# Up products of two experts divided at row tiles, expert outputs weighed in another order, and the final sums and queues of an eight-expert layer rearranged

## The chip, the cores and the metric

The kernel runs on one core of one Trainium2 chip. The metric is the device time of one execution in microseconds; before the change the median of three runs is 286.31 us (286.28 to 287.2).

## What is computed

A selective scan over 8 sequences of 256 tokens with 128 features, then a layer of eight experts (the reference, cut to the part that the change touches):

```python
# x: 2048 tokens x 128, after the scan and its residual; h = layernorm(x)
probs = softmax(h @ router_weight.T); topk_probs, selected = top_k(probs, 2)
# each expert takes at most capacity = 640 of its tokens, those of largest weight first
pre  = einsum('ech,edh->ecd', expert_inputs, ff_pre_act_weight)    # 8 x 640 x 512
gate = einsum('ech,edh->ecd', expert_inputs, gate_weight)
expert_out = einsum('ecd,ehd->ech', pre * silu(gate), ff_post_act_weight)   # 8 x 640 x 128
out[token] += expert_out[slot] * kept_weight[slot]                 # two experts a token
return x + out
```

## The kernel before

All engines run streams of their own, written out by hand, and meet at semaphores. Up to about 158 us lie the scan and the router; neither is touched. Then the experts e = 0 to 7 follow (the text calls them experts 1 to 8).

**Rows in.** A table of each expert's tokens is made by 16 small matmuls (`table`, L1540) from 16 one-hot matrices that VectorE writes (`one_hot`, L778) and their columns (`columns`, L782, L784). VectorE turns it into row numbers (`gather_rows`, L794 to L797; `scatter_rows`, L805 to L809), GpSimd gathers 5 tiles of 128 rows (`gathers`, L1264) up to three experts ahead (LEAD). TensorE turns the tiles (`turn`, L1554) into two PSUM banks, the first QA = 3 tiles in bank 4, the other two in bank 6. ScalarE copies each bank as the high part (`spread_tokens`, L1089), VectorE writes the rest as the low part (`tokens_low`, L816). The weights are divided the same way (`weights_high`, L1081, `weights_low`, L822).

**Up products.** Expert e has 8 units: two halves of HALF = 320 of the 640 columns, four units of 128 hidden rows in each. A unit is twice three F32R matmuls (`three`, L1561 to L1563), gate and up. ScalarE applies Silu (`gates`, L1099) and VectorE multiplies (L840). There are two PSUM buffers for each, so a unit waits for the readers of the unit two before it.

**Output.** `down` (L1582) makes five row tiles of 128, each of 4 f32 products (two passes each), into banks 5 and 6. TensorE's order for an expert is: up, tiles 1 and 2, `turn` of the next expert, tiles 3 and 4, the table of expert e + 3 (for e = 0 ahead of tiles 3 and 4), tile 5. In expert 1 the first half runs after the turns of tiles 1 to 3, each behind 8 clock-keeping matmuls (`keep_clock`, L1330), and the turns of tiles 4 and 5 and a table stand between the halves. In expert 8 (`last_expert`) tiles 1 and 2 come behind the sixth unit, the others behind all hidden values, in five banks of their own.

**Rows out.** ScalarE scales each tile by its token weights (`weigh`, L1118, one behind each of the first five Silus of the next expert; `weigh_last`, L1129), and GpSimd scatters it (`scatters`, L1273) into one of three planes in HBM: a token's first and second choice have a plane each, expert 8 a third. SP loads planes 1 and 2 into `bbc` and `cbc` when experts 5 to 7 have been scattered (L474), and the last plane in four pieces when expert 8 has (L480). VectorE adds the residual (L881), plane 2 (L884) and the pieces (L888), and SP stores each piece (L483).

The order of the last expert's gates and weighings, which is of use below:

```python
                    if e and un < NQ:
                        weigh(e - 1, un)
                    if last and un == 2 * FC - 2:
                        weigh_last(e, range(2))
```

## Time and profile before

| | |
|---|---|
| median of three runs | 286.31 us |
| the profiled execution | 287.6 us, span 285.8 us, mean granted TensorE clock 0.936 |
| TensorE busy | 239.8 us (84%) |
| VectorE busy | 232.2 us (81%) |
| ScalarE busy | 126.3 us (44%) |
| GpSimd busy | 194.1 us (68%) |
| chain that ended last | TensorE 41%, VectorE 29%, issue 12%, GpSimd 9%, DMA 4%, ScalarE 2% |
| bytes moved by DMA | 28.37 MB, 99 GB/s over the span |

The span runs from the first to the last instruction; the execution's own time is 1.8 us longer. "Busy" is the union of an engine's instructions. Times in the rows below count from the span's start. L12 is line 12 of the kernel before; PE is TensorE, PEld its weight loads, DVE VectorE, ACT ScalarE, POOL GpSimd, SP the engine that issues most DMAs (SPq: its queue of instructions). A name after `<-` in brackets is what ended the idle time before an instruction. Matmuls are pipelined, so the distance of their starts, not their length, is what one costs.

### The profile page before, as it was taken

The page shows a single profiled execution, that of the slowest core. Times are in us where ns is not written, and L with a number is a line of the kernel's source. Part 1 is how long each engine was busy: PE and PEld are TensorE (multiplying, and loading weights), DVE is VectorE, ACT ScalarE, POOL GpSimd, SP SyncE. Part 2 cuts the span into 40 slices and gives each one's busy share as a digit, 9 for nine tenths or more (in the row PEclk, how much of TensorE's full clock was granted, in tenths as well). Part 3 has the DMA queues.
Part 4 walks back from the last instruction along what each step waited for, and adds up shares of the span by engine and source line. Part 5 has one row for each costly group of instructions (what it writes and reads, how often), then busy time and mean ns, then how long its engine had stood idle before and what let it go on. Part 6 is the DMA issues. An engine that isn't in the chain of part 4 may idle for free.

```text
span 285.8 us, 4443 instructions
## 1 busy us (share of the span) xinstructions
PE 239.8 (84%) x1467; PEld 165.1 (58%) x1467; DVE 232.2 (81%) x566; ACT 126.3 (44%) x270; POOL 194.1 (68%) x174
## 2 busy tenths in 40 slices
PE   6997979979996878797918988999999999999800
PEld 4642224315333323341715778899999999999700
DVE  3999999999999999998878877587878874555163
ACT  4585447727763655360220023364553736455300
POOL 2499998997799878897200477576777777744620
PEclk9999899987999999888977999999999999999965
DMA  7175380147014800110170022334242524310467
GB/s 208 52 175 195 73 213 8 33 111 224 2 22 105 243 0 0 37 37 0 39 256 2 22 55 48 87 119 141 65 156 57 160 72 145 88 37 22 136 256 268
DMA packets 23255, 28.37 MB, mean 99 GB/s; under 512 B 2816, under 2 KB 15296, under 8 KB 22848
## 3 DMA queue, kind: packets, MB, share of 16 engines
q1 hardware_dynamic: 20160, 22.64, 26.8%
q0 software_dynamic: 2560, 5.25, 6.8%
q10 hardware_dynamic: 512, 0.19, 0.3%
q8 instruction: 12, 0.20, 0.3%
q14 instruction: 11, 0.09, 0.1%
HBM read 14.97 MB, written 8.91 MB: 84 GB/s over the span
## 4 chain that ended last, share of the span: by engine, by line
PE 41%; DVE 29%; issue 12%; POOL 9%; DMA 4%; ACT 2%; SPq 0%; DVEq 0%; ACTq 0%; POOLq 0%
PE psum L1582 12%; DVE ring L561 10%; DVE ring L552 9%; PE psum L1561 6%; PE psum L1562 6%; PE psum L1563 6%; POOL ring L1224 4%; PE psum L1330 3%; DVE ring L778 2%; PE psum L1540 2%; POOL xn L1165 2%; PE psum L1396 2%; DMA wdt_s<-in_wdt 2%; DMA xn<-planes 1%; PE psum L1554 1%
## 5 line engine op out<-in xcount | busy, mean ns | idle before, releaser
L1224 POOL TENSOR_TENSOR ring<-ring,cbc 128x1024 f32<-128x1024 f32 x31 | 73.5, 2378 | 8.4 <-DVE ring L561 8.3
L561 DVE TENSOR_TENSOR_SCAN ring<-psum,ring 128x1024 f32<-128x1024 f32 x32 | 72.9, 2280 | 0.0
L1264 POOL DMA_INDIRECT ring<-rows,gid x40 | 38.4, 961 | 35.0 <-DVE gid L797 22.6
L982 ACT ACTIVATE psum<-psum,nega 128x510 f32<-128x510 f32 x64 | 39.5, 656 | 42.7 <-PE psum L1356 41.6
L1356 PE MATMUL psum<-stack,sel_r 128*128 128x512 f32 x116 | 47.2, 487 | 11.9 <-DVE ring L561 9.1
L1273 POOL DMA_INDIRECT planes<-ring,sid x40 | 40.3, 1008 | 19.3 <-issue 10.9
L840 DVE TENSOR_TENSOR ring<-psum,ring 128x320 f32<-128x320 f32 x64 | 31.4, 491 | 23.2 <-ACT ring L1099 18.4
L1356 PEld LDWEIGHTS psum<-stack,sel_r 128*128 128x128 f32 x116 | 20.1, 198 | 49.8 <-DVE ring L561 30.5
L1099 ACT ACTIVATE ring<-psum 128x320 f32<-128x320 f32 x64 | 28.1, 438 | 42.7 <-PE psum L1563 42.7
L1561 PE MATMUL psum<-parts,win_p 128*128 128x320 f32 x128 | 41.0, 320 | 2.0 <-DVE parts L816 2.0
L1396 PE MATMUL psum<-ring,cst 128*32 128x512 f32 x128 | 38.8, 665 | 3.2 <-POOL ring L1224 3.0
L552 DVE TENSOR_TENSOR ring<-psum,bbc 128x512 f32<-128x512 f32 x64 | 40.6, 676 | 0.9 <-PE psum L1356 0.5
L1582 PE MATMUL psum<-w_s,ring 128*128 128x128 f32 x320 | 39.6, 277 | 1.1 <-DVE ring L840 1.1
L1562 PE MATMUL psum<-parts,win_p 128*128 128x320 f32 x128 | 39.6, 309 | 0.0
L1563 PE MATMUL psum<-parts,win_p 128*128 128x320 f32 x128 | 39.6, 309 | 0.0
L1582 PEld LDWEIGHTS psum<-w_s,ring 128*128 128x128 f32 x320 | 37.6, 192 | 1.5 <-DVE ring L840 1.3
L1330 PE MATMUL psum<-zero 128*128 128x256 bf16 x187 | 24.6, 293 | 3.4 <-DVE fullest L684 2.4
L1561 PEld LDWEIGHTS psum<-parts,win_p 128*128 128x128 f32 x128 | 24.0, 187 | 2.8 <-issue 1.5
L778 DVE TENSOR_SCALAR ring<-iota_b,r 128x128 bf16<-128x128 bf16 x128 | 24.9, 268 | 0.0
L1562 PEld LDWEIGHTS psum<-parts,win_p 128*128 128x128 f32 x128 | 24.1, 188 | 0.0
L1563 PEld LDWEIGHTS psum<-parts,win_p 128*128 128x128 f32 x128 | 24.0, 188 | 0.0
L1330 PEld LDWEIGHTS psum<-zero 128*128 128x128 bf16 x187 | 19.3, 105 | 7.6 <-issue 3.2
(174 smaller groups left out, 281.7 us busy)
## 6 DMA issues: line engine op xcount, KB each, us to landing
stack<-parts SPq DMA_DIRECT2D x16, 256.0 KB, 3.8
planes<-zero SPq DMA_DIRECT2D x3, 1024.0 KB, 6.8
win_s<-in_wg SPq DMA_DIRECT2D x8, 256.0 KB, 3.8
win_s<-in_w SPq DMA_DIRECT2D x8, 256.0 KB, 4.8
w_s<-in_w SPq DMA_DIRECT2D x8, 256.0 KB, 2.8
xt<-in_x SPq DMA_DIRECT2D x4, 256.0 KB, 4.5
out<-xt SPq DMA_DIRECT2D x4, 256.0 KB, 4.5
rows<-xn SPq DMA_DIRECT2D x4, 256.0 KB, 2.8
```

The source lines that it names most:

```text
L552: v.tensor_tensor(uu[:, vv % RING, k, :], bank(SPREAD_X + k), bbc[:, bass.ts(c, CH)], ALU.mult).then_inc(s_input, 1)
L561: v.tensor_tensor_scan(hh[:, s].rearrange("p a b -> p (a b)"), decays(c, vv), uu[:, s].rearrange("p a b -> p (a b)"), 0.0, ALU.mult, ALU.a ...
L982: a.activation(at, at, ACT.Exp, scale=nega[:, g:g + 1]).then_inc(s_decay, 1)
L1224: g.tensor_tensor(hc[:, s], hh[:, s], cb, ALU.mult).then_inc(s_product, 1)
L1273: g.indirect_dma_start(out=planes, out_offset=bass.IndirectOffsetOnAxis(ap=sid[:, b, q:q + 1], axis=0), in_=ye[:, b, q, :], in_offset=None ...
L1330: mm(bank(at, 2 * D), z[:, 0:P], z, start=True, stop=True)
L1356: return mm(to, sel, stack[:, grp // 8, kind, c % 2 * CH:(c % 2 + 1) * CH], start=True, stop=True)
L1396: ins = mm(psum[rows_of, YB, :], wred[:, o:o + QUAD], hc[:, s, k, :], start=False, stop=(sub == QUAD - GD))
L1561: mm(out_, win_p[:, b, 0, k, fs], xe_p[:, b, 0, cs], start=True, stop=False)
L1562: mm(out_, win_p[:, b, 0, k, fs], xe_p[:, b, 1, cs], start=False, stop=False)
L1563: return mm(out_, win_p[:, b, 1, k, fs], xe_p[:, b, 0, cs], start=False, stop=True)
L1582: ins = mm(place, hT[:, b, f, q * P:(q + 1) * P], w2_s[:, b, f, :], start=(f == 0), stop=(f == FC - 1))
```

## The change

- Expert 1's tokens are turned and spread as 2 + 3 tiles and not 3 + 2, and its up products are divided 256 + 384; expert 8's are divided 384 + 256. The others keep 320 + 320 (and 3 + 2 tiles). VectorE writes expert 1's first low part behind the ninth one-hot matrix of expert 3, not behind the sixteenth.
- In expert 1 the table of expert 4 comes behind row tiles 3 and 4 on TensorE, and its gather ids on VectorE behind the low parts of expert 2's tokens.
- Expert 7's first two row tiles are put in bank 7 and weighed right behind its gates, ahead of the spread of expert 8's tokens; the other three are weighed behind that spread, ahead of expert 8's gates. A new semaphore tells of the first two.
- Expert 8's first two tiles are weighed behind the sixth Silu, not the seventh, and its third output tile is made before TensorE waits for the last hidden values.
- VectorE's final sums wait until GpSimd has issued the last scatter.
- Pieces 2 and 4 of the last plane are loaded and stored by ScalarE's queue, 1 and 3 by SP's.

```diff
@@ -39,6 +39,7 @@
 PIECES = 4
+EARLY_TILES = 2
 RANK = 64
@@ -59,8 +60,9 @@
 NQ = CAP // P
-QA = 3
-HALF = CAP // 2
+FIRST_TILES = (2,) + (3,) * (E - 1)
+FIRST_COLUMNS = (2 * P,) + (CAP // 2,) * (E - 2) + (3 * P,)
+WIDEST = 3 * P
 EPS_LN = 1e-05
@@ -370,10 +374,26 @@
         out_flat = out.rearrange("(p j) d -> p (j d)", p=P)
+        last_plane = planes[(PLANES - 1) * T:PLANES * T, :].rearrange("(p j) d -> p (j d)", p=P)
         def piece(a, k):
             return a[:, k * (T // PIECES):(k + 1) * (T // PIECES)]
+        def half_of(e, k):
+            a = FIRST_COLUMNS[e]
+            return slice(0, a) if k == 0 else slice(a, CAP)
+        def part_of(e, k):
+            a = FIRST_TILES[e] * P
+            return slice(0, a) if k == 0 else slice(a, CAP)
+        def down_place(e, q):
+            at = 7 if e == E - 2 and q < EARLY_TILES else 5 + q // 4
+            return psum[:, at, (q % 4) * P:(q % 4 + 1) * P]
         def landed(e):
@@ -475,10 +495,9 @@
             sp.wait_ge(s_scattered[(E - 1) % LEAD], landed(E - 1))
-            last_plane = planes[(PLANES - 1) * T:PLANES * T, :].rearrange("(p j) d -> p (j d)", p=P)
-            for k in range(PIECES):
+            for k in range(0, PIECES, 2):
                 nc.sync.dma_start(piece(xn_flat, k), piece(last_plane, k)).then_inc(s_last_plane_loaded[k], 16)
-            for k in range(PIECES):
+            for k in range(0, PIECES, 2):
                 sp.wait_ge(s_summed_up, 3 + k)
@@ -811,9 +830,9 @@
             def tokens_low(e, b, parts_=(0, 1)):
                 for k in parts_:
-                    w, bk, o = ((QA * P, 4, 0), (CAP - QA * P, 6, QA * P))[k]
+                    cs = part_of(e, k)
                     dve.wait_ge(s_xe, 2 * e + k + 1)
-                    v.tensor_tensor(xe_p[:, b, 1, o:o + w], bank(bk, w), xe_p[:, b, 0, o:o + w].bitcast(F32),
+                    v.tensor_tensor(xe_p[:, b, 1, cs], bank(4 + 2 * k, cs.stop - cs.start), xe_p[:, b, 0, cs].bitcast(F32),
                                     ALU.subtract).then_inc(s_xe_low, 1)
             def weights_low(e, b, k):
@@ -837,22 +856,21 @@
                         dve.wait_ge(s_down, e - 1)
-                    v.tensor_tensor(hT[:, b, f, half * HALF:(half + 1) * HALF], psum[:, un % 2, 0:HALF],
-                                    sg[:, un % 2, :], ALU.mult).then_inc(s_hidden, 1)
+                    cs = half_of(e, half)
+                    w = cs.stop - cs.start
+                    v.tensor_tensor(hT[:, b, f, cs], psum[:, un % 2, 0:w], sg[:, un % 2, 0:w], ALU.mult).then_inc(s_hidden, 1)
                     if new < E:
...
                     columns(new)
-                if e == 0:
-                    gather_rows(new)
                 if e + 1 < E:
...
                             weights_low(e + 1, 1 - b, k)
-                if e and new < E:
+                if new < E:
                     gather_rows(new)
@@ -866,8 +884,8 @@
                         ins.then_inc(s_first_one_hot, 1)
-                if e == LEAD - 1:
-                    tokens_low(0, 0, (0,))
+                    if e == LEAD - 1 and j == 8:
+                        tokens_low(0, 0, (0,))
                 if e:
@@ -877,6 +895,7 @@
             dve.wait_ge(s_base_loaded, 16)
+            dve.wait_ge(s_all_issued, 1)
             dve.wait_ge(s_plane_loaded[0], 16)
@@ -1082,11 +1101,11 @@
             def spread_tokens(e, b, parts_=(0, 1)):
                 for k in parts_:
-                    w, bk, o = ((QA * P, 4, 0), (CAP - QA * P, 6, QA * P))[k]
+                    cs = part_of(e, k)
                     if k == 0 and e > 1:
...
                     act.wait_ge(s_rows_turned, 2 * e + k + 1)
-                    a.activation(xe_p[:, b, 0, o:o + w], bank(bk, w), ACT.Copy).then_inc(s_xe, 1)
+                    a.activation(xe_p[:, b, 0, cs], bank(4 + 2 * k, cs.stop - cs.start), ACT.Copy).then_inc(s_xe, 1)
             def gates(e):
@@ -1096,12 +1115,14 @@
                         act.wait_ge(s_hidden, g - 1)
-                    a.activation(sg[:, un % 2, :], psum[:, 2 + un % 2, 0:HALF], ACT.Silu).then_inc(s_silu, 1)
+                    cs = half_of(e, un // FC)
+                    w = cs.stop - cs.start
+                    a.activation(sg[:, un % 2, 0:w], psum[:, 2 + un % 2, 0:w], ACT.Silu).then_inc(s_silu, 1)
                     if e == 0 and un == FC - 1:
                         spread_tokens(0, 0, (1,))
-                    if e and un < NQ:
+                    if e and not last and un < NQ:
                         weigh(e - 1, un)
-                    if last and un == 2 * FC - 2:
+                    if last and un == 2 * FC - 3:
                         weigh_last(e, range(2))
@@ -1112,11 +1133,13 @@
                     act.wait_ge(s_scatter_ids, 2 * e + 2)
-                    act.wait_ge(s_down, e + 1)
                     if e >= LEAD:
                         act.wait_ge(s_scattered[b], landed(e - LEAD))
-                a.activation(ye[:, b, q, :], psum[:, 5 + q // 4, (q % 4) * P:(q % 4 + 1) * P], ACT.Copy,
-                             scale=kw[:, b, q:q + 1]).then_inc(s_weighed, 1)
+                if e == E - 2 and q < EARLY_TILES:
+                    act.wait_ge(s_first_down, 1)
+                elif q in (0, EARLY_TILES):
+                    act.wait_ge(s_down, e + 1)
+                a.activation(ye[:, b, q, :], down_place(e, q), ACT.Copy, scale=kw[:, b, q:q + 1]).then_inc(s_weighed, 1)
             def weigh_last(e, tiles):
@@ -1132,9 +1155,22 @@
                 gates(e)
+                if e == E - 2:
+                    for q in range(EARLY_TILES):
+                        weigh(e, q)
                 if e + 1 < E:
                     spread_tokens(e + 1, 1 - e % 2)
+                if e == E - 2:
+                    for q in range(EARLY_TILES, NQ):
+                        weigh(e, q)
             weigh_last(E - 1, range(2, NQ))
+            act.wait_ge(s_scattered[(E - 1) % LEAD], landed(E - 1))
+            for k in range(1, PIECES, 2):
+                nc.scalar.dma_start(piece(xn_flat, k), piece(last_plane, k)).then_inc(s_last_plane_loaded[k], 16)
+            for k in range(1, PIECES, 2):
+                act.wait_ge(s_summed_up, 3 + k)
+                nc.scalar.dma_start(piece(out_flat, k), piece(bbc, k)).then_inc(s_result_stored, 16)
@@ -1281,6 +1317,7 @@
                 scatters(e)
+            pool.sem_inc(s_all_issued, 1)
@@ -1543,16 +1580,18 @@
             def turn(e, tiles=range(NQ)):
                 b = e % LEAD
+                qa = FIRST_TILES[e]
                 for q in tiles:
-                    if e == 0 and q < QA:
+                    if e == 0 and q < qa:
                         keep_clock(WARM["gathered"])
...
                         pe.wait_ge(s_xe_low, 2 * e)
-                    if q == QA and e > 1:
+                    if q == qa and e > 1:
                         pe.wait_ge(s_weighed, NQ * (e - 1))
-                    ins = t.transpose(psum[:, 4 + 2 * (q // QA), (q % QA) * P:(q % QA + 1) * P], gx[:, b, q, :], ident)
-                    if q in (QA - 1, NQ - 1):
+                    ins = t.transpose(psum[:, 4 + 2 * (q >= qa), (q - qa * (q >= qa)) * P:(q - qa * (q >= qa) + 1) * P],
+                                      gx[:, b, q, :], ident)
+                    if q in (qa - 1, NQ - 1):
                         ins.then_inc(s_rows_turned, 1)
             def three(out_, w_col, b, k, cs):
@@ -1571,11 +1610,12 @@
                         pe.wait_ge(s_silu, g - 1)
-                    cs = slice(half * HALF, (half + 1) * HALF)
-                    three(psum[:, 2 + un % 2, 0:HALF], f, b, 0, cs)
+                    cs = half_of(e, half)
+                    w = cs.stop - cs.start
+                    three(psum[:, 2 + un % 2, 0:w], f, b, 0, cs)
                     if above_zero(g - 1):
                         pe.wait_ge(s_hidden, g - 1)
-                    three(psum[:, un % 2, 0:HALF], f, b, 1, cs).then_inc(s_up, 1)
+                    three(psum[:, un % 2, 0:w], f, b, 1, cs).then_inc(s_up, 1)
             def down_tile(b, q, place):
@@ -1590,25 +1630,25 @@
                 for q in tiles:
-                    ins = down_tile(b, q, psum[:, 5 + q // 4, (q % 4) * P:(q % 4 + 1) * P])
+                    ins = down_tile(b, q, down_place(e, q))
                 return ins
             def expert(e):
...
                 if e == 0:
-                    turn(0, range(QA))
+                    turn(0, range(FIRST_TILES[0]))
                     up(0, 0, range(FC))
-                    turn(0, range(QA, NQ))
+                    turn(0, range(FIRST_TILES[0], NQ))
                     table(LEAD - 1)
...
                     up(e, b, range(2 * FC))
-                down(e, b, range(0, 2))
+                ins = down(e, b, range(0, EARLY_TILES))
+                if e == E - 2:
+                    ins.then_inc(s_first_down, 1)
                 turn(e + 1)
-                if e == 0:
-                    table(e + LEAD)
                 down(e, b, range(2, 4))
-                if 0 < e < E - LEAD:
+                if e + LEAD < E:
                     table(e + LEAD)
@@ -1622,8 +1662,9 @@
                 up(e, b, range(FC + 2, 2 * FC))
+                down_tile(b, 2, bank(LAST_BANK[2], P)).then_inc(s_down_tile, 1)
                 pe.wait_ge(s_hidden, (e + 1) * 2 * FC)
-                for q in range(2, NQ):
+                for q in range(3, NQ):
                     down_tile(b, q, bank(LAST_BANK[q], P)).then_inc(s_down_tile, 1)
```

## Rows read from the trace of the kernel before

**Rows 1.** Timeline of expert 1: start, length, engine, line, operation, count, idle before.

```profile
164.33 2.69 DVE L778 TENSOR_SCALAR ring<-iota_b,r 128x128 bf16<-128x128 bf16 x16
...
165.29 0.27 PE L1554 MATMUL psum<-cst,ring 128*128 128x128 f32 x1
...
167.81 0.39 PE L1561 MATMUL psum<-parts,win_p 128*128 128x320 f32 x1 [1.26 <-DVE parts L816]
...
172.96 0.41 PE L1561 MATMUL psum<-parts,win_p 128*128 128x320 f32 x1 [0.77 <-DVE parts L816]
...
179.74 0.57 PE L1540 MATMUL psum<-rq,ring 128*128 128x25 bf16 x16 [0.49 <-DVE rq L784]
...
182.90 0.39 PE L1561 MATMUL psum<-parts,win_p 128*128 128x320 f32 x1
```

**Rows 2.** The chain that ended last, in order of time: start, length, what.

```profile
268.28 2.96 PE psum L1582 x24
...
271.26 0.38 ACT ring L1129
...
272.93 3.58 DMA planes<-ring,sid
...
277.83 4.17 DMA xn<-planes
...
282.02 0.69 DVE bbc L888
```

**Rows 3.** Timeline of TensorE alone: F32R products of 512 and of 320 columns.

```profile
18.06 0.39 PE L1354 MATMUL psum<-parts,sel_r 64*128 64x512 f32 x1
18.29 0.39 PE L1355 MATMUL psum<-parts,sel_r 64*128 64x512 f32 x1
...
183.13 0.31 PE L1562 MATMUL psum<-parts,win_p 128*128 128x320 f32 x1
...
189.84 0.31 PE L1562 MATMUL psum<-parts,win_p 128*128 128x320 f32 x1
```

**Rows 4.** Both forms of two lines, min/median/max ns, inside 245 to 268.

```profile
L1089 ACT ACTIVATE parts<-psum x2: 377/434/492, 255.2 to 255.6; 128x384 fp32r<-128x384 f32 x1, 128x256 fp32r<-128x256 f32 x1
L816 DVE TENSOR_TENSOR parts<-psum,parts x2: 415/486/557, 255.8 to 256.2; 128x384 fp32r<-128x384 f32 x1, 128x256 fp32r<-128x256 f32 x1
```

**Rows 5.** Timeline of GpSimd's issues, and a weighing of ScalarE ahead of one.

```profile
196.09 0.99 POOL L1264 DMA_INDIRECT ring<-rows,gid  x1 [1.59 <-DVE gid L797]
...
259.42 0.36 ACT L1118 ACTIVATE ring<-psum,kw 128x128 f32<-128x128 f32 x1
...
260.53 0.97 POOL L1273 DMA_INDIRECT planes<-ring,sid  x1 [6.17 <-ACT ring L1118]
...
265.63 0.97 POOL L1273 DMA_INDIRECT planes<-ring,sid  x1 [0.30 <-issue]
```

**Rows 6.** Timeline between expert 7 and expert 8.

```profile
255.23 0.77 ACT L1089 ACTIVATE parts<-psum 128x384 fp32r<-128x384 f32 x2 [1.22 <-PE psum L1554]
...
256.56 1.28 DVE L822 TENSOR_TENSOR win_p<-win_s,win_p 128x512 fp32r<-128x512 f32 x2
...
257.90 0.41 PE L1561 MATMUL psum<-parts,win_p 128*128 128x320 f32 x1
```

**Rows 7.** Timeline of SP's queue at the end.

```profile
267.96 0.33 SPq L474 DMA_DIRECT2D bbc<-planes  x1
...
276.52 1.74 SPq L480 DMA_DIRECT2D xn<-planes  x4
```

**Rows 8.** The scatters' line, issues from 180 to 267.

```profile
DMA to landing us min/median/max: 2.2/2.2/3.4
```

**Rows 9.** Timeline of VectorE's final sums.

```profile
273.15 2.29 DVE L881 TENSOR_TENSOR bbc<-bbc,xt 128x2048 f32<-128x2048 f32 x1 [4.93 <-DMA bbc<-planes]
276.19 2.29 DVE L884 TENSOR_TENSOR bbc<-bbc,cbc 128x2048 f32<-128x2048 f32 x1 [0.74 <-DMA cbc<-planes]
279.75 1.29 DVE L888 TENSOR_TENSOR bbc<-bbc,xn 128x512 f32<-128x512 f32 x2 [1.27 <-DMA xn<-planes]
```

4 lines of the change are left out of this document (3 added, 1 removed).

## The prediction

> **What bounds the kernel now.** I first read the chain that ended last, in order of time, then the stretches that the change touches, one engine at a time. From the first weight product of expert 2 (e = 1 in the code) to the last of expert 8 the chain is TensorE with no gap worth naming, so whatever moves TensorE's start there moves everything behind it. Expert 1 is different: TensorE waits for low parts and for the one-hot columns [rows 1]. The last 27 us are a relay [rows 2]: the output products of expert 8, its last weighing on ScalarE at 271.26, the last scatter at 272.93, 3.58 us until it has landed, four loads of the last plane, and the final addition at 282.02. DMA and VectorE, not TensorE, set those last 10 us. The profiled execution took 287.6 us with a span of 285.8; the runs' median is 286.31, so I work a difference in the span and take it from 286.31.
>
> **Prices of narrower and wider products.** The up products are F32R. At 320 columns one follows the other in (189.84 - 183.13) / 45 = 0.149 us; at 512 columns in 0.23 us [rows 3]. A straight line through the two gives 0.42 ns per column: 0.122 us at 256, 0.176 at 384. A unit (six products) then takes 0.73 and 1.06 us, in place of 0.89 for 320. The pair sums to the same, so the division as such is free for TensorE. For ScalarE's spread and VectorE's low part I take 0.38 and 0.41 us at 256 columns, 0.49 and 0.56 at 384 [rows 4]; Silu and the product with it I take at 0.44 and 0.49 for 320, with 0.06 us less or more for 64 columns. No row shows F32R products of 256 columns. The lower bound of their cost is the line, the upper one, as long as they stay one-pass products, is no gain over 320 (0.149): 24 x 0.027 = 0.65 us in each of the two experts, most of it hidden in expert 1 by the stall below.
>
> **Expert 1.** The first half now needs two turned tiles, not three. Tile 2 of the gathered rows is turned at 165.29, and before the third stand 8 clock-keeping matmuls and the turn, 0.98 us; these go off the path. Spread and low part of 256 columns save another 0.26. VectorE is free in time: the low part is now put behind the ninth of sixteen one-hot matrices (about 0.17 us each from 164.33, so 165.84), and the spread ends at 165.98. The first product moves from 167.81 [rows 1] to 166.57, 1.24 earlier. VectorE still does seven one-hot matrices, the columns and the scatter ids before the first Silu product, so that one ends at 169.2, and unit 3's second three products, due at 168.45, wait 0.8 for it. The half ends at 170.3. Three turns (0.33), the spread and low part of 384 columns: the second half starts at 172.0 in place of 172.96. In it VectorE sets the pace, four units of product plus four one-hot matrices, 1.06 us each now and 1.14 wider, so its columns end at 179.2, not 179.7. That matters no longer: the table of expert 4, for which TensorE stood still 0.49 us [rows 1], now comes behind the output products of row tiles 3 and 4 (1.78 us), which cover it. TensorE: units end 176.3, tiles 1 and 2 178.1, turns 178.65, tiles 3 and 4 180.4, table 180.8, tile 5 181.7. The first product of expert 2 starts at 181.8 in place of 182.90: **1.1 us gained**. Bounds: 1.24 if the stalls close, 0.6 if the later half is slower in VectorE than I count. Moved behind the token low parts, the gather ids of expert 4 come 0.7 us later than now; GpSimd starts those gathers later by that, but it idles 1.59 us before the next five [rows 5], and the rows are needed three experts on, so nothing is lost.
>
> **Experts 2 to 7** keep their sizes, and each of their releases is relative to TensorE; 1.1 us passes through. At the end of expert 7 ScalarE now weighs two tiles (0.26 us each, pipelined) before it spreads the tokens of expert 8. It can start when tile 2 is done, about 254.85, so the spread starts at 255.36 and not 255.23, and behind it VectorE's token low parts and weight low parts, which end at 257.84, 0.06 before the first product of expert 8 [rows 6]. There was no slack, so TensorE gets **0.1 us** of the 0.13 back as a wait. Bounds: 0 and 0.3 (two weighings at full length). Where the two tiles are put (bank 7, the table's) costs nothing: the last table was read in expert 5.
>
> **Expert 8.** Let U be its first product, now 257.90. Halves of 384 and 256 columns: four units 4.2 us; then the sixth unit waits for unit 4's hidden values, 0.2, as the wide Silu and product (1.27 behind the last of the unit) outlast the narrow unit; units 5 and 6 1.46, two output tiles 1.78, units 7 and 8 1.46: the up products end at U + 9.1 (now 9.17, with a 0.2 us wait for expert 7's last weighing, which goes). The third output tile needs only the first half and runs at once, 0.89, while the last Silu and product (0.38 + 0.41 and three hand-overs) end 1.05 behind. Now all three tiles wait for them. The third is done at U + 10.0, the last weighing starts at U + 12.1 in place of U + 13.36 [rows 2, 6]. But GpSimd sets the pace: a scatter takes 0.97 + 0.30 us, and one that waited starts 0.75 behind its weighing (259.78 to 260.53) [rows 5]. Third scatter U + 11.3, fifth U + 13.84; now 272.93 - 257.90 = 15.03. **1.2 us gained**; 0.6 if the 256-column products cost 0.149, 1.4 at best. The first two scatters go at about 264.5 and 265.8 and leave GpSimd free in time. The three parts add to 1.1 - 0.1 + 1.2 = 2.2: last scatter at 270.7.
>
> **Landing.** Expert 7's last scatter was issued at 265.63 and had landed by 267.96, when SP went on, 2.33 us; expert 8's took 3.58 [rows 2, 5, 7], and 2.2 is the median of all earlier ones [rows 8]. Between them lies the load of the two other planes, 2 MB from 267.96 to 276.1. That load waits for expert 7's scatters. They were begun by weighings inside expert 8; the last three can now be weighed right behind expert 7's last product, from 257.0: scatters at 258.2, 259.5, 260.8, landed 263.1. The load then runs 263.1 to 271.3, and the last scatter's descriptors are ready at 271.7. It should land like expert 7's, **1.25 us gained**, with 0.4 us to spare; bounds 0 (still under the load) and 1.35. Landed: 273.0 in place of 276.5.
>
> **Final sums.** VectorE's two long sums (2.29 each, begun 273.15 and 276.19 when their planes came [rows 9]) now wait for the last issue: 270.7 + 0.97 + 0.35 = 272.0. They end at 276.7. Queued behind the wait are only these sums and the piece additions. The first piece of the last plane lands 3.2 us behind the scatter (279.75 - 276.5), so 276.3: the sums are late by 0.4, and the added wait costs that. Four additions at 0.65 end at 279.35; by the loads alone (5.5 from scatter to last piece, 4.17 from its issue [rows 2], plus 0.69) it would be 279.2. So both ends meet, and this stage takes **0.1** from the sum. SP issues the four loads within 1.74 us [rows 7], the last 1.31 behind the first (277.83 - 276.52); with two queues it comes one issue of about 0.45 behind, some 0.8 us sooner, but VectorE is by then the slower side, and paired pieces may land together: -0.3 to +0.3. The stores take over 3.09 us from the last addition to the span's end, unchanged.
>
> Of the scatters under the sums the trace has a case: the first sum began at 273.15, 0.22 us into the last scatter's issue, and that scatter was landed by 276.5 all the same [rows 2, 9]. The Trainium skill (SBUF — State Buffer, Who interferes with whom) says that a tensor_tensor with two SBUF inputs competes with GpSimd's reads but has no 2-port mode, while descriptor generation needs the write interface; the trace agrees, and by it the added wait protects nothing: without it the sum of this part would be better by up to 0.4. The Trainium skill (DMA: Bandwidth & Descriptors, Issuing engines are not separate DMA queues) says that a second issuing engine saves only issue time; by it the most that the second queue gives is the 0.8 above.
>
> **Sum.** 2.2 + 1.25 - 0.1 = 3.35 us: span 282.45, profiled execution 284.25, median 286.31 - 3.35 = 282.96.
>
> **Rivals.**
> (a) The loads still cover the last scatter. For it: 0.4 us of slack in 8, and the early scatters of expert 8 share their DMA. Against: two landings of 2.2 to 2.33 with nothing beside them. The landing's 1.25 goes: 284.2.
> (b) Expert 1 or expert 8 give half of what I count (VectorE's order, 256-column products no cheaper): 0.6 + 0.6 lost, 284.1.
> (c) The paired pieces land late or the queue of ScalarE is slow to begin: 0.6 lost behind the scatters, 283.6.
> (d) Slower: F32R products of 256 columns run at the rate of full f32 products. The f32 output products need 2.96 / 24 = 0.12 us for each 128-column pass, two passes a product [rows 2]; 256 columns would be 0.46 us, and 48 of them cost 48 x 0.34 = 16 us: 299. It decides from 3.35 / 48 = 0.07 us over my 0.122. Against: 64 columns more and 192 more are one-pass, on one line [rows 3].
> (e) The change doesn't do what it says (the last scatter isn't earlier, since GpSimd's pace holds it, and only the loads move): landing alone, 1.25, so 285.1.
>
> **How the numbers follow.** Forecast as summed, 0.45; (a) 0.15; (b) 0.15; (c) 0.1; (d) 0.04; (e) 0.06; the rest, 0.05, unnamed of either sign. The range takes in (a), (b), (c) and best ends of the bounds (1.24 at expert 1, 1.4 at expert 8, 0.3 at the loads: 282.2): 282.2 to 284.7. A difference under 0.3%, 0.86 us, can't be told from none: faster by more 0.91, within 0.04, slower 0.05.
>
> **What would show it.** Right: first F32R product near 166.6, the first of expert 2 near 181.8 with no wait before expert 4's table; first of expert 8 near 256.9 with a wait of some 0.1 on VectorE's low parts; planes' load issued near 263; last scatter near 270.7 and landed 2.3 later; VectorE without a gap from 272.0 to 279.35. Wrong: gaps between 256-column products over 0.15; a last scatter that lands over 3 us behind its issue; VectorE waiting for pieces.

## The result and the profile after

The changed kernel took 284.49 us (median of 16 runs, 284.1 to 286.42) against 286.36 (16 runs, 285.98 to 287.66) of the kernel before, run beside it. The ratio is 0.9935, 95% interval 0.9918 to 0.9952: 1.87 us faster. I had forecast 283.0, a gain of 3.35 us. The sign and the range hold; the size is 1.5 us short, and one step of the sum missed by that much, the landing of the last scatter.

The profiled execution took 284.33 us with a span of 282.4, 3.4 less than the 285.8 of before. Not all of that is the change. The first windows of both kernels show it (columns: stretch, length, busy time of each engine with its instructions, granted clock, DMA share, GB/s). Of before:

```profile
20.00:60.00 40.00, 33.71 (x118) 12.66 (x118) 39.28 (x40) 21.99 (x38) 38.80 (x29) 0.96 0.40 109
60.00:100.00 40.00, 36.33 (x132) 14.69 (x132) 40.00 (x48) 23.24 (x43) 34.89 (x25) 0.91 0.45 119
```

Of after:

```profile
20.00:60.00 40.00, 32.20 (x118) 12.33 (x118) 39.57 (x42) 21.77 (x38) 38.78 (x29) 1.00 0.39 108
60.00:100.00 40.00, 34.96 (x132) 14.31 (x133) 40.00 (x48) 23.22 (x43) 35.27 (x25) 0.96 0.46 119
```

TensorE had a granted clock of 0.96 and 0.91 there before, 1.00 and 0.96 after, in code that the change doesn't touch, and the one-hot matrices of expert 3 begin at 163.18 and not at 164.33 [rows 1]. 1.15 us of the 3.4 is that. The executions of both kernels fall into two clumps some 1.1 us apart (before: 285.98 to 286.52 and 287.20 to 287.66; changed: 284.10 to 284.54 and 285.30 to 285.43, with one of 286.42), and the profile of before is one of the upper clump, that of the changed kernel one of the lower. From these one-hot matrices to the end the span fell from 121.47 to 119.22, 2.25 us; the medians moved 1.87. I compare such distances below, not positions in the span. All landmarks are from the timelines, in us. "Issue" is GpSimd's work of making a scatter's descriptors, the list of moves that the DMA engines carry out; "last scatter's issue" is its start, and "landed" the issue of the loads that waited for the scatter.

```
stretch                                    before   after   gain   forecast
one-hots of expert 3 -> first of expert 2   18.57   17.45   1.12    1.1
-> first product of expert 8                75.00   75.14  -0.14   -0.1
-> last scatter's issue                     15.03   13.63   1.40    1.2
-> landed                                    3.59    3.86  -0.27    1.25
-> end of the last addition                  6.20    6.26  -0.06   -0.1
-> end of the span                           3.08    2.88   0.20    0
```

One line stands out: the landing is 1.52 us worse than forecast. The other lines together are 0.42 better, which leaves 2.25 for the 3.35. Expert 1, first (timeline of TensorE; start, length, engine, line, operation, count, idle before), which answers to [rows 1]:

```profile
165.44 0.36 PE L1600 MATMUL psum<-parts,win_p 128*128 128x256 f32 x1 [1.03 <-DVE parts L835]
165.64 0.28 PE L1601 MATMUL psum<-parts,win_p 128*128 128x256 f32 x1
...
166.83 0.28 PE L1602 MATMUL psum<-parts,win_p 128*128 128x256 f32 x1
...
168.03 0.38 PE L1600 MATMUL psum<-parts,win_p 128*128 128x256 f32 x1 [0.48 <-DVE ring L861]
...
170.88 0.45 PE L1600 MATMUL psum<-parts,win_p 128*128 128x384 f32 x1 [0.78 <-DVE parts L835]
171.16 0.34 PE L1601 MATMUL psum<-parts,win_p 128*128 128x384 f32 x1
...
175.04 0.34 PE L1602 MATMUL psum<-parts,win_p 128*128 128x384 f32 x1
...
179.33 0.56 PE L1577 MATMUL psum<-rq,ring 128*128 128x25 bf16 x16
...
180.63 0.40 PE L1600 MATMUL psum<-parts,win_p 128*128 128x320 f32 x1
```

The first product stands 2.26 us behind the first one-hot matrix (3.48 before). Products of 256 columns follow each other by (166.83 - 165.64) / 10 = 0.119 us, those of 384 by (175.04 - 171.16) / 22 = 0.176. The wait in the third unit for the first Silu product is there (0.48), and in front of the table of expert 4 there is none.

Between experts 7 and 8, answering to [rows 6]:

```profile
254.43 1.28 DVE L841 TENSOR_TENSOR win_p<-win_s,win_p 128x512 fp32r<-128x512 f32 x2
...
255.77 0.45 PE L1600 MATMUL psum<-parts,win_p 128*128 128x384 f32 x1
```

VectorE's weight low parts end at 255.71, and the product that needs them starts 0.06 behind: the wait of 0.14 that the early weighings cost. Now the end. The chain that ended last (start, length, what), for [rows 2]:

```profile
266.22 0.38 ACT ring L1152
...
266.86 0.97 POOL planes L1309
...
268.13 0.61 POOL planes L1309
...
268.80 0.60 POOLq L113
269.40 3.84 DMA planes<-ring,sid
...
273.26 3.67 DMA xn<-planes
...
277.02 1.90 DVE bbc L907 x3
```

The last scatter still needs 3.84 us from its issue to its landing, as if nothing had been done about it. The timeline of all engines says why; it answers to [rows 5, 7, 9]:

```profile
268.13 0.97 POOL L1309 DMA_INDIRECT planes<-ring,sid  x1 [0.30 <-ACT ring L1152]
268.82 2.29 DVE L900 TENSOR_TENSOR bbc<-bbc,xt 128x2048 f32<-128x2048 f32 x1 [2.66 <-POOLq L1320]
269.40 2.55 POOL L1309 DMA_INDIRECT planes<-ring,sid  x1 [0.30 <-issue]
271.22 2.29 DVE L903 TENSOR_TENSOR bbc<-bbc,cbc 128x2048 f32<-128x2048 f32 x1
273.26 0.79 SPq L499 DMA_DIRECT2D xn<-planes  x2
273.26 0.84 ACTq L1170 DMA_DIRECT2D xn<-planes  x2
277.02 2.50 DVE L907 TENSOR_TENSOR bbc<-bbc,xn 128x512 f32<-128x512 f32 x4 [3.51 <-DMA xn<-planes]
```

By the description of the change VectorE's final sums wait until the last scatter is issued. They don't: the first long sum begins at 268.82, while GpSimd is still at the fourth scatter. What it waited for is line 1320, `pool.sem_inc`, carried out by GpSimd's queue and not by the engine: the word came some 0.6 us before the last issue began and over 3 us before it ended. And the last scatter's issue takes 2.55 us, where the four of expert 8 before it take 0.97 each. It ends at 271.95, 0.84 us behind the end of the sum (271.11).

### The profile page after: what moved, and what is told of

Read it like the earlier page. It is cut to its first block, busy times and chain, and to the rows that moved or that the text cites. A ratio compares the mean times of both kernels' runs of the same rounds, so it can differ in the third digit from the quotient of the medians.

```text
span 282.4 us, 4428 instructions
## 1 busy us (share of the span) xinstructions
PE 235.0 (83%) x1459; PEld 164.0 (58%) x1459; DVE 231.8 (82%) x566; ACT 126.5 (45%) x270; POOL 195.6 (69%) x174
## 3 DMA queue, kind: packets, MB, share of 16 engines
q10 hardware_dynamic: 1088, 1.24, 1.3%
## 4 chain that ended last, share of the span: by engine, by line
PE 44%; DVE 23%; issue 12%; POOL 11%; DMA 6%; ACT 1%; DVEq 0%; ACTq 0%; POOLq 0%; SPq 0%
PE psum L1622 12%; DVE ring L571 8%; PE psum L1600 7%; DVE ring L580 7%; PE psum L1601 6%; PE psum L1602 6%; POOL ring L1260 5%; PE psum L1367 5%; POOL xn L1201 2%; DMA wdt_s<-in_wdt 2%; PE psum L1433 2%; PE psum L1577 2%; DMA stack<-parts 2%; PE psum L1592 1%; DMA planes<-ring,sid 1%
## 5 line engine op out<-in xcount | busy, mean ns | idle before, releaser
L1393 PE MATMUL psum<-stack,sel_r 128*128 128x512 f32 x116 | 45.5, 473 | 14.1 <-DVE ring L580 11.5
L1309 POOL DMA_INDIRECT planes<-ring,sid x40 | 42.0, 1049 | 17.4 <-issue 10.0
L861 DVE TENSOR_TENSOR ring<-psum,ring 128x320 f32<-128x320 f32 (+2 forms) x64 | 31.3, 491 | 21.7 <-ACT ring L1120 17.2
L1393 PEld LDWEIGHTS psum<-stack,sel_r 128*128 128x128 f32 x116 | 19.3, 190 | 49.9 <-DVE ring L580 33.9
L1120 ACT ACTIVATE ring<-psum 128x320 f32<-128x320 f32 (+2 forms) x64 | 28.1, 438 | 39.8 <-PE psum L1602 39.8
L1600 PE MATMUL psum<-parts,win_p 128*128 128x320 f32 (+2 forms) x128 | 41.2, 322 | 2.3 <-DVE parts L835 1.8
L1433 PE MATMUL psum<-ring,cst 128*32 128x512 f32 x128 | 36.1, 638 | 4.7 <-POOL ring L1260 4.7
L1601 PE MATMUL psum<-parts,win_p 128*128 128x320 f32 (+2 forms) x128 | 39.6, 309 | 0.0
L1602 PE MATMUL psum<-parts,win_p 128*128 128x320 f32 (+2 forms) x128 | 39.6, 309 | 0.0
```

What stands on the lines that cost most here:

```text
L1309: g.indirect_dma_start(out=planes, out_offset=bass.IndirectOffsetOnAxis(ap=sid[:, b, q:q + 1], axis=0), in_=ye[:, b, q, :], in_offset=None ...
L1393: return mm(to, sel, stack[:, grp // 8, kind, c % 2 * CH:(c % 2 + 1) * CH], start=True, stop=True)
L1433: ins = mm(psum[rows_of, YB, :], wred[:, o:o + QUAD], hc[:, s, k, :], start=False, stop=(sub == QUAD - GD))
L1600: mm(out_, win_p[:, b, 0, k, fs], xe_p[:, b, 0, cs], start=True, stop=False)
L1601: mm(out_, win_p[:, b, 0, k, fs], xe_p[:, b, 1, cs], start=False, stop=False)
L1602: return mm(out_, win_p[:, b, 1, k, fs], xe_p[:, b, 0, cs], start=False, stop=True)
```

## The experiments

My theory after the result: the long sum, once it is running, holds up the scatter's making of descriptors until the sum ends, and the early word lets it run. Rivals: the loads of the two other planes are still in the way (rival a of the forecast); the two queues for the last loads cost the time; or a part of the gain isn't there at all. The kernels ran in three groups, the kernel before beside each: fence to sums_behind_landing (before: 287.02), expert1_only to old_weighing (286.52), and the last with the three probes (286.51). The kernel before itself had medians from 286.36 to 287.02 in them, so a difference of medians or ratios between groups is rough by some 0.7 us, and there the sizes are taken from the traces. "The fence" is the edit of the first experiment; the kernels from fence_one_queue on keep it where the text says so.

```
kernel                 median us   ratio to before [95%]
changed kernel          284.49     0.9935 [0.9918, 0.9952]
fence                   282.77     0.9845 [0.9824, 0.9865]
no_wait                 285.63     0.9964 [0.9946, 0.9982]
fence_one_queue         283.37     0.9865 [0.9843, 0.9887]
sums_behind_landing     283.74     0.9885 [0.9864, 0.9907]
expert1_only            285.42     0.9955 [0.9938, 0.9971]
experts78_only          286.45     0.9994 [0.9970, 1.0017]
halves8                 283.72     0.9895 [0.9864, 0.9926]
old_weighing            285.62     0.9974 [0.9958, 0.9990]
fence_no_expert1        283.80     0.9898 [0.9863, 0.9933]
```

### fence: the word comes from GpSimd's engine

```diff
+        mark = sb("mark", [P, 1])
...
-            pool.sem_inc(s_all_issued, 1)
+            g.memset(mark[:], 0.0).then_inc(s_all_issued, 1)
```

> The changed kernel, but the word that all scatters are issued comes from a GpSimd instruction (a memset of one column behind the last scatter), so it can't come before that scatter's descriptors are made. Theory A, VectorE's first long sum began 0.58 us ahead of the last scatter's issue and held it: the last issue takes 0.97 us again and not 2.55, the scatter lands 2.3 us behind its start and not 3.84, the sums begin 1.3 us behind that start and end 6.0 behind it, the last addition ends 8.6 behind it in place of 10.1: 1.5 us faster than the changed kernel's 284.5, so 283.0. Theory B, the last issue was long for another reason (descriptors of the plane loads or of the scatters before it): it stays at 2.5 us, the sums begin 2.9 us behind its start, and the time is 284.5 or more.

Measured: 282.77 us, ratio 0.9845 [0.9824, 0.9865], its interval wholly below that of the changed kernel. Its slowest execution (283.19) is faster than the changed kernel's fastest (284.10). Timeline of all engines:

```profile
269.88 0.97 POOL L1310 DMA_INDIRECT planes<-ring,sid  x1 [0.30 <-issue]
270.85 0.11 POOL L1321 MEMSET mark<- 128x1 f32 x1
271.05 2.29 DVE L901 TENSOR_TENSOR bbc<-bbc,xt 128x2048 f32<-128x2048 f32 x1 [4.42 <-POOL mark L1321]
272.14 0.80 SPq L500 DMA_DIRECT2D xn<-planes  x2
...
273.45 2.29 DVE L904 TENSOR_TENSOR bbc<-bbc,cbc 128x2048 f32<-128x2048 f32 x1
275.90 2.50 DVE L908 TENSOR_TENSOR bbc<-bbc,xn 128x512 f32<-128x512 f32 x4 [0.16 <-DMA xn<-planes]
```

The memset of one column stands behind the last scatter on the engine, and its end is the word. Let S be the start of the last issue. The first sum begins at S + 1.17, not at S - 0.58 as in the changed kernel, 1.75 us later, and everything behind it ends sooner: the issue takes 0.97 again, the scatter has landed at S + 2.26, and the last addition ends at S + 8.52 (S + 10.12 in the changed kernel), 1.60 us sooner. The loads of the other planes stand as in the changed kernel (issued 8.15 us ahead of S here, 8.12 there), so rival (a) is out.

### no_wait: no word at all

```diff
-            dve.wait_ge(s_all_issued, 1)
...
-            pool.sem_inc(s_all_issued, 1)
```

> The changed kernel without VectorE's wait for the last issue. Theory A (a long sum with both inputs in SBUF that has begun holds up a scatter's issue): the first sum begins near 266.1 (times as in the changed kernel's trace), when plane 1 has landed, and holds the third scatter's issue (266.86) until 268.4; the second begins near 270.3 and holds the fourth or fifth; one or two issues of 2 to 3.2 us, the last scatter lands 1 to 2 us later than in the changed kernel: 285.5 to 286.5. Theory B (such a sum doesn't touch the issue): every issue takes 0.97, the last scatter lands near 271.7, the sums are done by 272.7 and only the pieces count: 282.9.

Measured: 285.63 us, ratio 0.9964. Timeline:

```profile
266.10 2.29 DVE L898 TENSOR_TENSOR bbc<-bbc,xt 128x2048 f32<-128x2048 f32 x1
266.82 2.42 POOL L1307 DMA_INDIRECT planes<-ring,sid  x1 [0.43 <-ACT ring L1150]
269.54 0.97 POOL L1307 DMA_INDIRECT planes<-ring,sid  x1 [0.30 <-issue]
269.93 2.29 DVE L901 TENSOR_TENSOR bbc<-bbc,cbc 128x2048 f32<-128x2048 f32 x1 [1.53 <-DMA cbc<-planes]
270.82 2.24 POOL L1307 DMA_INDIRECT planes<-ring,sid  x1 [0.30 <-issue]
```

Two sums, two held scatters. The issue of 266.82 ends at 269.24, 0.85 behind the first sum's end (268.39); that of 270.82 ends at 273.06, 0.84 behind the second's (272.22). The issue of 269.54 had begun 0.39 before the second sum: 0.97. So the early word, poor as it is, is worth something: it saves one of the two. From the first product of expert 8 to the end of the span this kernel takes 27.68 us, the changed one 26.63.

### fence_one_queue: both halves of the last loads and stores on SP

```diff
-            for k in range(0, PIECES, 2):
+            for k in range(PIECES):
...
-            act.wait_ge(s_scattered[(E - 1) % LEAD], landed(E - 1))
-            for k in range(1, PIECES, 2):
```

It keeps the fence; ScalarE's share of the loads and stores is dropped.

> As the run with the memset, but SP loads and stores all four pieces. Theory A (both queues feed the same DMA engines; a second saves only issue time, and pieces loaded in pairs land later each): the first piece lands 3.2 us behind its issue and not 3.7, the last addition ends 8.5 behind the last scatter's start: within 0.15 us of the run with two queues. Theory B, the second queue is worth the 0.8 us of issue time that it saves on the last piece: 0.5 to 0.8 us slower than with two queues.

Measured: 283.37, ratio 0.9865 [0.9843, 0.9887]; the intervals of this and of fence overlap. The medians differ by 0.60, which is what the second theory gave. But the two profiled executions differ by 0.77, and 0.61 of that lies ahead of expert 3's one-hot matrices (they begin at 164.24, in fence at 163.63), where the kernels are the same. Behind the last scatter the trace gives: the additions end at S + 8.39 with one queue and at S + 8.52 with two, but the span ends at S + 11.64 and S + 11.42. Pairs of loads issued together bring the first piece later (3.66 us behind the issue in the chain of fence, where 3.2 was the distance before), and the second queue gets back more in the stores (the span ends 3.25 us behind the last addition with one, 2.90 with two). In the traces it is worth about 0.2 us; whether the medians hold more than that is not shown.

### sums_behind_landing: the word is the landing

```diff
-            dve.wait_ge(s_all_issued, 1)
+            dve.wait_ge(s_scattered[(E - 1) % LEAD], landed(E - 1))
```

> The changed kernel with the sums behind the landing of the last scatter, not behind its issue. Theory A: the issue takes 0.97, landing 2.3 behind its start, sums from there, 4.65, additions 2.6: the last ends 9.7 behind the last scatter's start, 0.4 to 0.5 us faster than the changed kernel and 1.0 slower than the run with the memset. Theory B (the issue was long for another reason): landing 3.8 behind its start, sums to 8.5, additions to 11.1: 1 us slower than the changed kernel.

Measured: 283.74, ratio 0.9885 [0.9864, 0.9907]. The issue takes 0.97 here too and lands in 2.26 us, with no memset anywhere, so it is the sum's absence that frees it and not something that the memset does. Beside the changed kernel (284.49, another group) it is 0.75 us faster. But VectorE starts its 4.7 us of sums at the landing (271.67) and the additions end at S + 9.55: 1.03 us later than in fence, and 0.97 by the medians. Of the two places, the issue's end is the better one.

### expert1_only, experts78_only, fence_no_expert1: the parts alone

The first keeps only the division of expert 1, the second only the division of expert 8 and the early weighings of expert 7 (neither has the wait or the second queue), the third is fence without the division of expert 1. Of each edit only the constants are shown; the lines that go with them are undone too.

```diff
# expert1_only
-FIRST_COLUMNS = (2 * P,) + (CAP // 2,) * (E - 2) + (3 * P,)
+FIRST_COLUMNS = (2 * P,) + (CAP // 2,) * (E - 1)
...
# experts78_only, fence_no_expert1
-FIRST_TILES = (2,) + (3,) * (E - 1)
-FIRST_COLUMNS = (2 * P,) + (CAP // 2,) * (E - 2) + (3 * P,)
+FIRST_TILES = (3,) * E
+FIRST_COLUMNS = (CAP // 2,) + (CAP // 2,) * (E - 2) + (3 * P,)
```

> The kernel before with the change's part in expert 1 alone: tokens as 2 + 3 tiles, halves of 256 and 384 columns, the table of expert 4 behind output tiles 3 and 4. Theory: the first product of expert 2 comes 1.1 us earlier, measured from the first product of expert 1's old place behind the router, and all of it reaches the end, as every release behind it is relative to TensorE: 1.1 us faster than the kernel before. Rival: VectorE's wider halves and the later gathers give it back before expert 8: 0 to 0.4 us.

> The change in experts 7 and 8 alone (384 + 256 columns, third output tile sooner, weighings sooner), without expert 1's part, without the wait ahead of the long sums and with one queue. Theory A (a long sum holds the next scatter's issue): the plane loads now come 6 us sooner, both long sums begin between scatters, two issues take 2.2 to 2.4 us, the last scatter starts 15.1 us behind expert 8's first product, as before the change, and lands 3.5 behind that: no faster than the kernel before, within 0.3 us. Rival: the 1.4 us that this part gives ahead of the last scatter and the 1.25 of its landing both reach the end: 2 us or more faster than before.

> The run with the memset, with expert 1's part undone (3 + 2 tiles, 320 + 320 columns, the table of expert 4 ahead of output tiles 3 and 4). Theory, the parts add: 1.1 us slower than the run with the memset and 2.6 to 2.8 faster than the kernel before, as the last scatter lands 2.3 behind its start. Rival: without expert 1's part GpSimd or the plane loads come later and the landing is lost: 2.3 slower.

Measured: expert1_only 285.42, 1.1 us below its before (286.52), and its first product of expert 2 stands 17.44 us behind the one-hot matrices: the whole forecast of that part. experts78_only 286.45, which is no gain by the medians. Its profile is of an execution of 285.15 us, 1.3 below that median, and so it shows a part of the reason only. The last scatter is issued 13.65 us behind the first product of expert 8, 1.38 sooner than before, but it meets a running sum:

```profile
269.57 2.29 DVE L900 TENSOR_TENSOR bbc<-bbc,xt 128x2048 f32<-128x2048 f32 x1 [2.17 <-DMA bbc<-planes]
270.64 2.06 POOL L1302 DMA_INDIRECT planes<-ring,sid  x1 [0.30 <-issue]
```

In this kernel the load of the planes is issued 7.59 us behind expert 8's first product (10.06 before), and that brings the first sum forward to where it is running when the last scatter comes. The issue takes 2.06 us and ends 0.84 behind the sum's end at 271.86; the scatter lands 3.36 behind its start, not 2.26. From expert 8's first product to the end of the span the kernel takes 26.31 us: 1.59 less than before, and 1.42 more than fence_no_expert1 (24.89). I had expected two held issues and the last scatter at 15.1; this execution has one. Its planes' load came later than I had counted, as expert 7's last scatter, issued at 260.18 in 0.97 us, had landed only by 264.58, for a reason that I don't know. The ten executions range from 284.55 to 288.17; whether two scatters were held in others of them is not shown, and neither is my reading that the arrival of the planes decides which scatter is held.

With the fence and the second queue the same part brings 2.7 us (fence_no_expert1, 283.80 against 286.51). The 1.38 ahead of the last scatter is there in both traces, and the held issue took back 1.4 in one; the other 1.2 of the 2.65 us between their medians no trace shows. fence_no_expert1 is 1.03 us slower than fence (another group), which was expected as 1.1.

### halves8: expert 8 in 320 and 320 again

```diff
-FIRST_COLUMNS = (2 * P,) + (CAP // 2,) * (E - 2) + (3 * P,)
+FIRST_COLUMNS = (2 * P,) + (CAP // 2,) * (E - 1)
...
-                down_tile(b, 2, bank(LAST_BANK[2], P)).then_inc(s_down_tile, 1)
...
-                for q in range(3, NQ):
+                for q in range(2, NQ):
```

The fence is kept.

> The run with the memset, but expert 8 divided 320 + 320 again, so that the third output tile waits for the second half's hidden values. Theory: with all three tiles behind the last Silu and product the last scatter starts 14.9 us behind expert 8's first product and not 13.6: 1.3 us slower than the run with the memset, 284.1. Rival: the weighings in their new order alone set GpSimd's pace and the division is worth 0.3 us or less: 283.1.

Measured: 283.72, ratio 0.9895 [0.9864, 0.9926]. The median is 0.95 us over fence (another group; by the ratios it is 1.4), where I had expected 1.3. Its last scatter starts 14.54 us behind the first product of expert 8, 0.89 later than with 384 and 256, and GpSimd's timeline shows where:

```profile
268.65 0.97 POOL L1310 DMA_INDIRECT planes<-ring,sid  x1 [2.07 <-ACT ring L1153]
269.93 0.96 POOL L1310 DMA_INDIRECT planes<-ring,sid  x1 [0.30 <-issue]
271.20 0.97 POOL L1310 DMA_INDIRECT planes<-ring,sid  x1 [0.30 <-issue]
```

The third scatter waits 2.07 us for its tile, and the fourth and fifth follow it at the engine's own pace. With the third tile ready from the first half that wait is 0.42.

### old_weighing: expert 7's last weighings back inside expert 8

```diff
-                    if e and not last and un < NQ:
+                    if e and un < NQ:
...
-                if e == E - 2:
-                    for q in range(EARLY_TILES):
-                        weigh(e, q)
...
-                if e == E - 2:
-                    for q in range(EARLY_TILES, NQ):
-                        weigh(e, q)
```

The fence is kept.

> The run with the memset, but expert 7's five tiles are weighed inside expert 8's gates again, one behind each Silu. Theory: expert 7's scatters end 4.7 us later, so expert 8's first scatter starts 0.7 us later; the loads of the two planes run until behind the last scatter's issue, so that it lands 3.5 us behind its start and not 2.3; TensorE's wait of 0.1 ahead of expert 8 goes. 1.8 us slower than the run with the memset: 284.6. Rival: the plane loads don't touch the landing: 2.3 behind its start, and 0.6 us slower: 283.4.

Measured: 285.62, ratio 0.9974 [0.9958, 0.9990]. From expert 8's first product to the end of the span it takes 28.20 us, fence 25.07: 3.1 us more (2.85 by the medians, of two groups), where I had expected 1.8. Timeline:

```profile
269.82 0.97 POOL L1304 DMA_INDIRECT planes<-ring,sid  x1 [0.30 <-issue]
...
271.00 2.29 DVE L901 TENSOR_TENSOR bbc<-bbc,xt 128x2048 f32<-128x2048 f32 x1 [5.12 <-POOL mark L1315]
274.31 2.29 DVE L904 TENSOR_TENSOR bbc<-bbc,cbc 128x2048 f32<-128x2048 f32 x1 [1.02 <-DMA cbc<-planes]
274.62 0.80 SPq L500 DMA_DIRECT2D xn<-planes  x2
...
278.33 1.29 DVE L908 TENSOR_TENSOR bbc<-bbc,xn 128x512 f32<-128x512 f32 x2 [1.73 <-DMA xn<-planes]
```

Here the planes' load is issued at 265.76, which is 10.26 us behind expert 8's first product (5.50 in fence). The last issue takes 0.97, nothing holds it, and the scatter still lands only 4.80 us behind its start, over twice the 2.26. So the second way of delay that I had argued from, 2 MB of loads beside a scatter, is real, and larger than I had taken it: in the kernel before it cost 1.3 (3.58 against 2.3 [rows 2]). What it costs seems to go by when the load ends: the second sum starts as its plane lands, and the last scatter has landed 0.31 us behind that start here (274.62 and 274.31), 0.33 in the kernel before (276.52 and 276.19 [rows 7, 9]) and 0.35 in expert1_only. Three traces agree in this; no run moved the load alone. The second sum also waits 1.02 for its plane. And the wait of TensorE ahead of expert 8 is gone (75.01 us from expert 2's first product, 75.14 with the early weighings), which prices that at 0.13.

### The disputed cost by itself

Each kernel keeps the fence and adds one operation of VectorE that GpSimd's queue lets go at the early point. Its result is used by nothing; the sums then wait for the memset as in fence.

```diff
+            dve.wait_ge(s_early, 1)
# probe_two_sbuf
+            v.tensor_tensor(spare[:, 0:3 * CH], xt_flat[:, 0:3 * CH], xt_flat[:, CH:4 * CH], ALU.add)
# probe_psum
+            v.tensor_tensor(spare[:, 0:3 * CH], psum[:, 1:4, :].rearrange("p b n -> p (b n)"), xt_flat[:, 0:3 * CH], ALU.add)
# probe_copy
+            v.tensor_copy(spare[:], xt_flat)
...
+            pool.sem_inc(s_early, 1)
```

> The run with the memset, with one VectorE operation added, whose result nobody uses: 1536 columns, both inputs in SBUF, 1.7 us, released at the early word on which the changed kernel's first sum began, some 0.6 us ahead of the last scatter's issue. Theory (an operation with two SBUF inputs that has begun holds the issue, which then ends 0.84 behind it): the last issue takes 1.9 to 2.0 us. Rival (only the long sums, through something that they themselves wait for, hold it): 0.97.

> The same added operation, but its first input comes from PSUM, so that it has one SBUF input. Theory (two SBUF inputs hold the issue, one doesn't): the last issue takes 0.97. Rival (any long VectorE operation holds it): 1.9 to 2.0.

> The same place, with an f32 copy of 2048 columns from SBUF to SBUF. If it runs at twice the columns a cycle of a sum (about 1.1 us) and takes the second port for that, it ends 0.5 us behind the issue's start and the issue takes 1.3 to 1.4 us; if a copy never holds the issue, 0.97.

Timelines; both inputs in SBUF:

```profile
268.85 1.76 DVE L902 TENSOR_TENSOR spare<-xt 128x1536 f32<-128x1536 f32 x1 [2.67 <-POOLq L1325]
269.41 2.04 POOL L1314 DMA_INDIRECT planes<-ring,sid  x1 [0.30 <-issue]
```

one input in PSUM:

```profile
268.93 1.76 DVE L902 TENSOR_TENSOR spare<-psum,xt 128x1536 f32<-128x1536 f32 x1 [2.67 <-POOLq L1325]
269.50 0.97 POOL L1314 DMA_INDIRECT planes<-ring,sid  x1 [0.31 <-issue]
```

a copy from SBUF to SBUF:

```profile
268.70 1.29 DVE L902 COPY spare<-xt 128x2048 f32<-128x2048 f32 x1 [2.67 <-POOLq L1325]
269.26 1.55 POOL L1314 DMA_INDIRECT planes<-ring,sid  x1 [0.30 <-issue]
```

The two sums have the same size, the same lead of 0.56 to 0.57 us and the same length: with both inputs in SBUF the issue ends 0.84 behind the operation, with one in PSUM it isn't touched. The copy, with its one input in SBUF, holds it as well (end 270.81, the copy's 269.99); it ran 1.29 us where I had guessed 1.1, hence 1.55 and not 1.3 to 1.4. One run each, 283.59, 282.72 and 282.97 us: the order is that of the holds, the differences are too small for single runs, and the verdict rests on the issues' lengths.

## Why the prediction was right and where it was wrong

**Expert 1: right.** 1.12 us for the 1.1 forecast; the first product 1.22 earlier (forecast 1.24), the wait behind the one-hot matrices is there but 0.48 and not 0.8, the table no longer waited for. expert1_only shows it alone, 1.1 us.

**Early weighings of expert 7: right.** They cost TensorE 0.14 (forecast 0.1), and old_weighing takes it away.

**Prices of the products: right.** 0.119 us at 256 columns and 0.176 at 384, against 0.122 and 0.176 from the line through [rows 3]. Rival (d) falls with that.

**Expert 8: right in mechanism, 1.40 us for 1.2.** GpSimd's pace behind the third scatter sets the end, as counted; I had put the third scatter at U + 11.3, and it came at U + 11.09. Part of that is luck: the third tile was done at U + 10.43, not U + 10.0, and its scatter began 0.66 behind, where the forecast left 1.3 between the two without a term for it. halves8 puts the division, with the early third tile that goes with it, at 0.9 of the 1.40.

**Landing: wrong, and it is the miss.** The step said "It should land like expert 7's, 1.25 us gained". Measured: 0.27 lost. Its first half, that the planes' load leaves the scatter alone once expert 7 is weighed sooner, is right: the load was issued at 261.28 (262.4 counted as in the trace of before, forecast 263.1), and fence, with the same load, lands in 2.26. What failed is the sentence in the part on the final sums that the landing rested on, that they "now wait for the last issue: 270.7 + 0.97 + 0.35 = 272.0". I took a `sem_inc` written behind a scatter for one that comes behind it. It came 0.6 us before that scatter began, the sum began first, and the scatter's issue stretched from 0.97 to 2.55: 1.58 us. 1.58 is nearly the difference between the forecast of this step and the result (1.25 + 0.27 = 1.52). That the time still fell inside the range is luck in this respect: the range reached up to 284.7 for rivals that did not happen.

Of a sum beside a scatter I had cited one case, that of [rows 9], where the scatter had begun 0.22 us before the sum, and concluded that such a sum costs a scatter nothing. That was the choice of the row, not its reading: the same trace of before holds the other order too. VectorE's weight low parts (both inputs in SBUF) beside two scatters, from the timeline of the kernel before:

```profile
231.73 1.29 DVE L822 TENSOR_TENSOR win_p<-win_s,win_p 128x512 fp32r<-128x512 f32 x2
231.79 1.46 POOL L1273 DMA_INDIRECT planes<-ring,sid  x1 [0.31 <-issue]
...
244.32 1.28 DVE L822 TENSOR_TENSOR win_p<-win_s,win_p 128x512 fp32r<-128x512 f32 x2
245.01 1.44 POOL L1273 DMA_INDIRECT planes<-ring,sid  x1 [0.30 <-issue]
```

1.46 and 1.44 us, where the median of the 40 scatters is 0.97. The first pair of operations starts 0.06 before the issue, its first member ends about 232.4, and the issue ends at 233.25, 0.85 behind; in the second case the issue begins beside the second member (end 245.60) and ends at 246.45. The price could have been worked out in advance, and the place to look was the spread of a line whose median I had used (970 ns, and 1464 at most), not the median.

The Trainium skill (SBUF — State Buffer, Who interferes with whom) says that issue order decides who blocks, and by that rule the runs agree: a sum begun 0.22 to 0.39 us behind the issue held nothing, one begun up to 1.07 before it held it beyond its end. It also says that a copy can hold descriptor generation and that an operation with at most one SBUF input, outside the modes that take both ports, doesn't; the probes agree (1.55 and 0.97 us). It infers that a tensor_tensor with two SBUF inputs does not hold it, and there the runs disagree: 2.55, 2.42, 2.24 and 2.04 us for 0.97. My sentence "the trace agrees, and by it the added wait protects nothing" was therefore wrong twice: the trace held cases against it, and a wait that really stood behind the issue protects 1.6 us beside the early word (8.52 for 10.12) and 2.86 beside no wait at all (282.77 for 285.63). The Trainium skill (PSUM — Partial Sum Buffer, Engine vs sequencer instructions) says that an increment on a sequencer instruction is no sign that the engine's earlier work is complete; the 0.6 us by which line 1320 was early agree with it, and its rule is to hang the increment on the producing instruction of the engine. The memset, an instruction of the engine behind the scatter, did the same service here: the sum began 1.17 us behind the last issue's start.

**Final sums: right in size, by luck.** 0.06 us lost for 0.1 forecast. In the changed kernel VectorE stood idle 3.51 us ahead of the pieces and not 0, since the late landing put off the pieces while the sums had begun early; in fence it stood idle 0.16, as the step had it, both ends meeting.

**Stores: 0.2 us that I had at nothing.** The span ended 2.88 us behind the last addition, not 3.08; with one queue and the fence 3.25. The Trainium skill (DMA: Bandwidth & Descriptors, Issuing engines are not separate DMA queues) says that a second issuing engine saves issue time only; 0.2 us agrees with that. The 0.8 that I had given as the most did not show in any trace, and the paired first pieces come later; the medians' 0.60 leaves open whether there is more than 0.2.

**The rivals.** (a) would have given 284.2, close to the 284.49 measured, and is still not what happened: in fence the loads are the same and the landing takes 2.26. (b) and (e) fall with the table of stretches. (c) is half right: the first paired piece lands 0.4 to 0.5 later, but VectorE's sums cover it as long as they begin where they should. Had the wait done what I took it for, the kernel would be fence: from the one-hot matrices of expert 3 it takes 117.67 us, 3.80 less than before, where the forecast had 3.35.

**What stays open.** Why the median of experts78_only lies 1.3 us above the execution profiled is not shown. The weight low parts hold scatters in the other experts too (1.44 and 1.46 above), but no run moved those low parts, so what that is worth is not known. Nor is it shown which interface of the memory is fought for; the runs show only which operands and which order matter. And the 1.15 us ahead of the experts, in code that was not touched, with granted clocks of 0.91 to 1.00, have no cause here.

## What to carry to other kernels

Before an operation is moved beside GpSimd's scatters or gathers, ask which of the two will start first, and whether the operation is of a kind that held one here (a sum with both inputs in SBUF, or an f32 copy from SBUF to SBUF); the longest issues of that line in the trace tell the price, its median doesn't. A word that is to come behind a GpSimd instruction must be carried by an instruction of the engine (a one-column memset costs 0.11 us), and an increment of the queue is not that. Where one part of a change brings an engine's work forward, time it alone and with the others: here the parts for experts 7 and 8 alone moved the median by 0.1 us, and with the memset (and the second queue) 2.7 us.

## What the hardware showed that I had not expected

A held scatter's issue ends 0.82 to 0.85 us behind the end of what held it, in the eight cases told of here, with operations of some 0.65 to 2.3 us, so all but some 0.13 us of its 0.97 is done afterwards. An increment in GpSimd's queue ran 0.6 us before the issue written ahead of it had begun, while the issue before that was under way. The last scatter, of 128 rows, has landed 2.26 to 2.27 us behind its start in six kernels in which nothing held it and the planes' load was over or in its last 0.9 us, and after 4.80 us in old_weighing, with an issue of the same 0.97 us.
